# Feed-forward stage: integers read as the low 16 bits of rounded words, last batch's rows by ScalarE, first gates by token chunk, first down chunk in halves

## The chip, the cores and the metric

The kernel runs on one core of a Trainium2 chip. Its time is the device time of one launch, in microseconds (us). It uses TensorE (PE), VectorE (DVE), ScalarE (ACT), GpSimd (POOL) and the DMA queue of SyncE (SP).

## The reference, cut to what matters

x has 4 x 512 tokens of 256 values. An attention over a context comes first and is added to x; the change does not touch it. Then the feed-forward part is added, which quantises at every step with one scale for the whole tensor:

```python
def act_qdq(x):
    qmax = 2.0 ** (ACT_BITS - 1) - 1.0              # ACT_BITS = 16
    scale = jnp.maximum(jnp.max(jnp.abs(x)) / qmax, 1e-12)
    return jnp.clip(jnp.round(x / scale), -qmax - 1.0, qmax) * scale

def fixed_qdq_u16(x):
    scale = 1.0 / 65536.0
    return jnp.clip(jnp.round(x / scale), 0.0, 65535.0) * scale

x = act_qdq(x)                                      # x: rows normalised by mean and variance
up = act_qdq(x @ lpbq_dequant(w_up).T)              # 256 -> 768
gate = act_qdq(x @ lpbq_dequant(w_gate).T)
sig = fixed_qdq_u16(jax.nn.sigmoid(gate))
gate = act_qdq(gate * sig)
o = act_qdq(gate * up)
return o @ lpbq_dequant(w_down).T                   # 768 -> 256
```

## The kernel before, in words

All 2048 tokens lie along the free axis; the 768 hidden values are six chunks (OT = 6) of 128 partitions. So gates and ups are six tiles of 128 x 2048 each: G[:, o * TOK:...] and U[o] (U[4] and U[5] lie in a tile named `early`). yt[0] (in `xs`) and yt[1] hold the sigmoids in turn. The attention part ends at 743 us of the span; `build_ffn` (L982 on) is one block in which each engine runs a list of its own, held together by semaphores:

- Rows of the last batch: GpSimd makes rstd (L1206, L1208), VectorE normalises four blocks of rows into Y (L1265), TensorE transposes them (L1092), ScalarE takes them out (L1133). The other batches have been done earlier.
- `scale(i, ...)` (L1230) turns a maximum over a tensor into its quantising scale: a reduction on VectorE, a transpose and a broadcast on TensorE (`largest`, L1069), three small operations on VectorE. It ends with `sc_done`. Work given as `meanwhile` runs on VectorE inside it: the first item ahead of the wait for TensorE's transpose, the others ahead of the wait for its broadcast.
- An integer is made by adding MAGIC = 1.5 x 2^23 to x / scale (`rounded` on ScalarE, L1145; `tensor_scalar` on VectorE) and subtracting MAGIC again (`integers` on ScalarE, L1179; VectorE at L1303, L1308, L1347, L1357). After the addition the low 16 bits of the 32-bit word are the integer in two's complement.
- The quantised rows are split in a high and a low part for 32-bit matmuls (L1281, L1282), chunk by chunk of 512 tokens (`yq_done`). TensorE runs through GU_J (L1037), 24 gate jobs and 24 up jobs of 6 matmuls (L1104) over 512 tokens into six PSUM banks; ScalarE evacuates each (L1141) and VectorE takes its maximum (L1287, L1313).
- Gates: ScalarE makes the sigmoid (L1165) and rounds it; VectorE converts it (L1308), GpSimd multiplies it with the gate for o = 0 to 4 (L1212), VectorE for o = 5 (L1338), and VectorE takes maxima (L1317).
- Ups: after their scale ScalarE rounds all six and converts two; after the scale of the products (GS) G is rounded, by VectorE for o = 0 (L1350) and ScalarE for the rest; VectorE multiplies o = 0 to 3 (L1357), then GpSimd o = 4 and 5 (L1218), and VectorE takes six maxima (L1363).
- Down: eight jobs of 256 tokens. ScalarE rounds a chunk (L1195), VectorE splits it in high and low (L1381, L1383), TensorE runs 36 matmuls (L1125), VectorE adds the result to x (L1372), SyncE writes it.
- `whole(n)` (L1083) runs n matmuls whose result nobody uses, ahead of the gates and of the down jobs.

The rotation of engines is fixed by the tuples of L1052 to L1056.

## Time and profile before

| | us |
|---|---|
| median of 3 runs | 929.11 |
| lowest, highest | 926.85, 929.6 |
| the profiled execution, whole | 926.25 |
| its span, first to last instruction | 924.3 |
| busy: PE, DVE, ACT, POOL | 817.0, 676.7, 482.1, 590.5 |

Rows of the timeline give start and duration, engine, line, operation, tiles written and read, shape and count, and in brackets the idle time of the engine before the row with what ended it. Rows of the chain give start, duration and what stood last. The mean duration of an instruction overlaps the next one's start a little, so starts are compared where a pace is wanted.

### The profile page before, as it was taken

To read this page: it belongs to the slowest core of one execution; us is meant where nothing else is said; L and a number is where in the kernel's file an instruction comes from. 1 tells how busy PE (TensorE), PEld (TensorE's weight loads), DVE (VectorE), ACT (ScalarE), POOL (GpSimd) and SP (SyncE) were. 2 spreads that over 40 slices of the span, in tenths; PEclk is the share of its full clock that TensorE was granted. 3 is DMA by queue.
4 is the path that set the end of the run, shared out by engine and by line. 5 is a ranking of instruction groups with operands and counts; after the bars stand their busy time and mean duration, and the time that the engine had idled before them with its cause. 6 is when DMAs were issued, how large, how long until landed. Compare 5 with 4: busy or idle time off the path is not lost. (4 is left out here: it accounts for less than half of the span.)

```text
span 924.3 us, 12924 instructions
## 1 busy us (share of the span) xinstructions
PE 817.0 (88%) x4779; PEld 529.6 (57%) x4779; DVE 676.7 (73%) x783; ACT 482.1 (52%) x688; POOL 590.5 (64%) x349
## 2 busy tenths in 40 slices
PE   7799998999999989999998999999889869962088
PEld 4555655566555555655655565655545558752088
DVE  6855868766777687758757786878877475699975
ACT  5354565635355655544555635354438434798650
POOL 3569877677778676778878586789887600251300
PEclk9899999999999999999999999999999979995589
DMA  8110000001000100010000002000010000000002
GB/s 275 35 58 12 13 12 13 12 12 60 9 25 1 24 0 23 13 58 12 12 12 12 13 12 80 12 12 13 15 43 1 1 1 1 0 1 0 0 25 68
DMA packets 19405, 23.19 MB, mean 25 GB/s; under 512 B 3600, under 2 KB 13968, under 8 KB 19344
## 3 DMA queue, kind: packets, MB, share of 16 engines
q1 hardware_dynamic: 18112, 22.29, 8.3%
q8 instruction: 40, 0.66, 0.3%
q10 hardware_dynamic: 1232, 0.07, 0.1%
q14 instruction: 21, 0.17, 0.1%
HBM read 11.87 MB, written 2.10 MB: 15 GB/s over the span
## 5 line engine op out<-in xcount | busy, mean ns | idle before, releaser
L753 DVE TENSOR_REDUCE mx<-ring 128x2 f32<-128x1024 f32 x192 | 229.2, 1220 | 117.7 <-PE ring L457 117.7
L929 POOL TENSOR_TENSOR acc<-acc,prob 128x1024 f32<-128x1024 f32 x96 | 230.5, 2401 | 34.9 <-ACT prob L577 22.4
L577 ACT ACTIVATE prob<-ring 128x1024 f32<-128x1024 f32 x128 | 127.3, 1023 | 131.9 <-PE ring L478 131.9
L929 POOL TENSOR_TENSOR acc<-acc,xs 128x1024 f32<-128x1024 f32 x47 | 115.1, 2449 | 5.8 <-POOL acc L929 2.5
L478 PE MATMUL ring<-qh,kh 64*128 64x512 f32 x384 | 91.1, 470 | 16.9 <-DVE mx L753 16.6
L577 ACT ACTIVATE xs<-ring 128x1024 f32<-128x1024 f32 x64 | 63.9, 1026 | 62.1 <-PE ring L478 62.1
L478 PEld LDWEIGHTS ring<-qh,kh 64*128 64x128 f32 x384 | 36.1, 184 | 87.3 <-issue 38.1
L457 PE MATMUL ring<-kh,qh 64*128 64x512 f32 x384 | 79.1, 433 | 2.3 <-ACT kh L551 1.2
L478 PE MATMUL ring<-qh,kl 64*128 64x512 f32 x384 | 76.6, 394 | 0.0
L478 PE MATMUL ring<-ql,kh 64*128 64x512 f32 x384 | 76.3, 393 | 0.0
L913 POOL TENSOR_TENSOR kcos<-kcos,rot 128x512 f32<-128x512 f32 x32 | 41.1, 1285 | 52.7 <-DVE kh L745 52.7
L910 POOL TENSOR_TENSOR rot<-rot,cs 128x512 f32<-128x512 f32 x32 | 41.1, 1285 | 41.9 <-DMA rot<-early 41.8
L490 PE MATMUL O<-prob,early 128*64 128x512 f32 x256 | 59.8, 598 | 0.0
L490 PE MATMUL O<-prob,vals 128*64 128x512 f32 x256 | 59.8, 598 | 0.0
L1212 POOL TENSOR_TENSOR f_G<-f_G,xs 128x2048 f32<-128x2048 f32 x3 | 13.8, 4597 | 67.2 <-DVE xs L1308 67.2
L457 PEld LDWEIGHTS ring<-kh,qh 64*128 64x128 f32 x384 | 36.8, 189 | 31.6 <-DVE mx L753 8.5
L373 PE MATMUL ring<-wgh,wdh 128*128 128x512 f32 x90 | 39.4, 438 | 14.1 <-ACT prob L577 6.1
L770 DVE RECIPROCAL rinv<-J 128x512 f32<-128x512 f32 x15 | 50.2, 3347 | 0.0
L926 POOL TENSOR_TENSOR acc<-prob 128x1024 f32<-128x1024 f32 x16 | 38.2, 2386 | 12.9 <-ACT prob L577 10.4
L555 ACT ACTIVATE early<-ring 128x512 f32<-128x512 f32 x29 | 17.3, 598 | 51.2 <-PE ring L373 51.2
L915 POOL TENSOR_TENSOR kl<-kcos,kh 128x512 fp32r<-128x512 f32 x32 | 41.3, 1291 | 2.5
L1104 PE MATMUL f_bank<-f_yh,wgh 128*128 128x512 f32 x96 | 38.4, 400 | 4.2 <-ACT early L1141 2.0
(257 smaller groups left out, 2007.5 us busy)
## 6 DMA issues: line engine op xcount, KB each, us to landing
rot<-early SPq DMA_DIRECT2D x128, 64.0 KB, 2.0
toks<-in_ctx SPq DMA_DIRECT2D x8, 512.0 KB, 5.0
out<-xs SPq DMA_DIRECT2D x8, 256.0 KB, 2.1
xs<-in_x SPq DMA_DIRECT2D x1, 1536.0 KB, 14.8
vals<-in_L_xattn_Wkv SPq DMA_DIRECT2D x2, 512.0 KB, 9.6
toks<-in_L_ffn_w_gate SPq DMA_DIRECT2D x1, 768.0 KB, 5.1
toks<-in_L_ffn_w_up SPq DMA_DIRECT2D x1, 768.0 KB, 7.8
cs<-in_L_ffn_w_down SPq DMA_DIRECT2D x1, 768.0 KB, 4.6
```

The source lines that it names most:

```text
L373: mm = pe.matmul(out, a(k), c(k), start=i == 0, stop=i == len(steps) - 1)
L457: mm = pe.matmul(M[:, h * 512:(h + 1) * 512], qh[n % 2][s, qt * 128:(qt + 1) * 128], kh[n % 2][s, c * 512:(c + 1) * 512], start=True, stop ...
L478: mm = pe.matmul(S[:, h * 512:(h + 1) * 512], a[s, cols], c[s, :], start=i == 0, stop=i == 3)
L490: mm = pe.matmul(O[64 * h:64 * h + 64, :], vals[p // 2][:, kt, p % 2 * 128 + 64 * h:][:, 0:64], prob[t % NP][:, h * 512:(h + 1) * 512], st ...
L577: nc.scalar.activation(prob[t % NP], ring[TURN["T", n, kt] % 3][:, :], ACT.Exp).then_inc(exp_done, 1)
L753: dve.tensor_reduce(mx[:, :, qt, c], M[:, :].rearrange("p (h k) -> p h k", h=2), AX.X, ALU.max).then_inc(max_done, 1)
L770: dve.reciprocal(rinv[:, :], J[BANK[k]]).then_inc(job_done[BANK[k]], 1)
L910: pool.tensor_tensor(rot[i], rot[i], sin_s[:, i * NQ:(i + 1) * NQ], ALU.mult).then_inc(sin_done[i], 1)
L913: pool.tensor_tensor(kcos[i], kcos[i], rot[i], ALU.add).then_inc(k_full[i], 1)
L915: pool.tensor_tensor(lo, kcos[i], hi.bitcast(F32), ALU.subtract).then_inc(k_lo[i], 1)
L929: pool.tensor_tensor(acc[:, :], acc[:, :], prob[t % NP], ALU.add).then_inc(add_done, KT - end if kt == end else 1)
L1104: mm = pe.matmul(o[:, :], a[:, (kt * 2 + g) * FF + ot * 128:][:, 0:128], c[:, kt * TOK + n * 512:][:, 0:512], start=i == 0, stop=i == len( ...
```

## The change

Four edits in `build_ffn`:

1. The rows of the last batch are normalised by ScalarE, one by one, with scale rstd and a bias -mean x rstd for which GpSimd makes two more small operations. TensorE's transposes wait for one row at a time.
2. GU_J begins with the gate jobs of output chunks 0 and 1, token chunk by token chunk.
3. `integers(v, dt)` is a view: the low 16-bit half of each 32-bit word. VectorE's products (o = 5 of gate and sigmoid; o = 0 to 3 of gate and up) read it with steps of two and write 32-bit floats; ScalarE's last sigmoid reads it too. The conversions in front of them are gone. The sigmoid of o = 5 is rounded by VectorE alone. Ups 0 and 1 are rounded by VectorE inside the scale GS, 4, 5, 2, 3 by ScalarE. The last gate product now runs inside the scale of the ups, and its maximum before that of o = 4.
4. The first down chunk of 256 tokens is rounded and split in two halves of 128, and TensorE waits for each half.

```diff
@@ -13,6 +13,7 @@
 F32 = mybir.dt.float32
...
+I16, U16 = mybir.dt.int16, mybir.dt.uint16
@@ -1032,9 +1033,14 @@
         Y = G[:, 0:QT * D]
+        def integers(v, dt):
+            return v.bitcast(dt).rearrange("p (n two) -> p n two", two=2)[:, :, 0]
         YT_J = [("YT", i) for i in range(DK)]
-        GU_J = [("GU", g, o, n) for g in range(2) for o in range(OT) for n in range(TOK // 512)]
+        GU_J = [("GU", 0, o, n) for n in range(TOK // 512) for o in range(2)] + \
+            [("GU", g, o, n) for g in range(2) for o in range(2 * (1 - g), OT) for n in range(TOK // 512)]
         DN_J = [("DN", i) for i in range(TOK // 256)]
@@ -1050,10 +1056,13 @@
         ACT_GATES, POOL_PRODUCTS = (2, 4, 5), (0, 1, 2, 3, 4)
-        ROUND_UPS, ACT_UPS, DVE_UPS = (0, 1, 4, 5, 2, 3), (4, 5), (0, 1, 2, 3)
-        ROUND_LAST, POOL_LAST = (1, 2, 3, 4, 5), (4, 5)
+        ACT_UPS, DVE_UPS = (4, 5, 2, 3), (0, 1)
+        ROUND_LAST, POOL_LAST, DVE_LAST = (1, 2, 3, 4, 5), (4, 5), (0, 1, 2, 3)
         UPS_BESIDE = {0: (1,), 1: (2,), 2: (3,), 3: (4, 5), 4: (), 5: ()}
+        DOWN_PARTS = [(0, 128), (128, 128)] + [(256 * i, 256) for i in range(1, len(DN_J))]
@@ -1087,8 +1096,8 @@
             pe.wait_ge(cst, 4)
...
                 o = free(k)
-                pe.wait_ge(y_done, 1)
                 for t in range(QT):
+                    pe.wait_ge(y_done, t + 1)
                     mm = pe.transpose(o[:, t * 128:(t + 1) * 128], Y[:, t * D + k[1] * 128:][:, 0:128], ident[:, :])
...
             largest(Y_)
@@ -1116,18 +1125,23 @@
             for k in DN_J:
...
                 i = k[1]
-                pe.wait_ge(ohigh_done, i + 1)
                 for t in range(2):
+                    pe.wait_ge(ohigh_done, i + 2 if i else t + 1)
                     steps = [(yh, c, it) for it in range(OT) for c in (wdh, wdl)] + [(yl, wdh, it) for it in range(OT)]
                     for s, (a, c, it) in enumerate(steps):
-                        if a is yl and t == 0 and it == 0:
-                            pe.wait_ge(oparts_done, i + 1)
+                        if a is yl and it == 0:
+                            pe.wait_ge(oparts_done, i + 2 if i else t + 1)
                         mm = pe.matmul(o[:, t * D:(t + 1) * D], a[:, i % 2 * 2048 + it * 256 + t * 128:][:, 0:128],
...
         def _(act):
+            act.wait_ge(rstd_step, 4)
+            for t in range(QT):
+                at = NT - QT + t
+                nc.scalar.activation(Y[:, t * D:(t + 1) * D], xs[:, at, :], ACT.Identity, scale=rstd[:, at:at + 1],
+                                     bias=ts.bias[:, at:at + 1]).then_inc(y_done, 1)
             for k in YT_J:
@@ -1159,39 +1173,44 @@
                 evacuate(k)
...
             for o in range(OT):
-                act.wait_ge(gq_done, o + 1)
+                g = G[:, o * TOK:(o + 1) * TOK]
+                if o in POOL_PRODUCTS:
+                    act.wait_ge(gq_done, o + 1)
+                else:
+                    act.wait_ge(gm_done, ACT_GATES.index(o) + 1)
+                    g = integers(g, I16)
                 if o >= 2:
                     act.wait_ge(gs_done[o % 2], o // 2)
-                nc.scalar.activation(yt[o % 2][:, :], G[:, o * TOK:(o + 1) * TOK], ACT.Sigmoid,
-                                     scale=sc[:, GATE:GATE + 1]).then_inc(sig_done, 1)
+                nc.scalar.activation(yt[o % 2][:, :], g, ACT.Sigmoid, scale=sc[:, GATE:GATE + 1]).then_inc(sig_done, 1)
                 if o + 2 in ACT_GATES:
                     rounded(G[:, (o + 2) * TOK:(o + 3) * TOK], rs[:, GATE:GATE + 1]).then_inc(gm_done, 1)
-                act.wait_ge(sig_done, o + 1)
-                rounded(yt[o % 2][:, :], 65536.0).then_inc(sm_done, 1)
+                if o in POOL_PRODUCTS:
+                    act.wait_ge(sig_done, o + 1)
+                    rounded(yt[o % 2][:, :], 65536.0).then_inc(sm_done, 1)
                 for n in UPS_BESIDE[o]:
...
             act.wait_ge(sc_done, UP + 1)
-            for o in ROUND_UPS:
+            def floats(v):
+                return nc.scalar.activation(v, v, ACT.Identity, bias=magic[:, 1:2])
+            for o in ACT_UPS:
                 rounded(U[o], rs[:, UP:UP + 1]).then_inc(uq_done, 1)
-            def integers(v):
-                return nc.scalar.activation(v, v, ACT.Identity, bias=magic[:, 1:2])
-            for o in ACT_UPS:
-                act.wait_ge(uq_done, ROUND_UPS.index(o) + 1)
-                integers(U[o]).then_inc(ui_done, 1)
+            for o in POOL_LAST:
+                act.wait_ge(uq_done, ACT_UPS.index(o) + 1)
+                floats(U[o]).then_inc(ui_done, 1)
             act.wait_ge(sc_done, GS + 1)
...
                     act.wait_ge(gsm_done, n + 1)
-                    integers(g).then_inc(gsi_done, 1)
+                    floats(g).then_inc(gsi_done, 1)
             act.wait_ge(sc_done, OO + 1)
-            for i in range(len(DN_J)):
-                v = G[:, :].rearrange("p (o t) -> p o t", o=OT)[:, :, i * 256:(i + 1) * 256]
+            for c, m in DOWN_PARTS:
+                v = G[:, :].rearrange("p (o t) -> p o t", o=OT)[:, :, c:c + m]
                 nc.scalar.activation(v, v, ACT.Identity, scale=rs[:, OO:OO + 1], bias=magic[:, 0:1]).then_inc(oq_done, 1)
         @block.gpsimd
@@ -1206,6 +1225,9 @@
             pool.tensor_scalar(ve[:, n:NT], mv[:, n:NT, 1], EPS, None, ALU.add).then_inc(rstd_step, 1)
...
             pool.tensor_tensor(rstd[:, n:NT], ve[:, n:NT], negh[:, :], ALU.pow).then_inc(rstd_step, 1)
+            pool.tensor_scalar(ts.bias[:, n:NT], mv[:, n:NT, 0], -1.0, None, ALU.mult).then_inc(rstd_step, 1)
+            pool.wait_ge(rstd_step, 3)
+            pool.tensor_tensor(ts.bias[:, n:NT], ts.bias[:, n:NT], rstd[:, n:NT], ALU.mult).then_inc(rstd_step, 1)
             for o in POOL_PRODUCTS:
...
                 pool.wait_ge(sq_done, o + 1)
@@ -1214,7 +1236,7 @@
             for n, o in enumerate(POOL_LAST):
...
                 pool.wait_ge(gsi_done, n + 1)
-                pool.wait_ge(ui_done, ACT_UPS.index(o) + 1)
+                pool.wait_ge(ui_done, n + 1)
                 pool.tensor_tensor(g, g, U[o], ALU.mult).then_inc(og_done, 1)
         @block.vector
@@ -1261,10 +1283,6 @@
             link(dve.tensor_reduce(ts.ends[:, NT + n:2 * NT], xs[:, n:NT, :], AX.X, ALU.min))
...
             dve.wait_ge(var_done, 1)
-            for t in range(QT):
-                ins = dve.tensor_scalar(Y[:, t * D:(t + 1) * D], xs[:, n + t, :], mv[:, n + t, 0:1], rstd[:, n + t:n + t + 1],
-                                        ALU.subtract, ALU.mult)
-            ins.then_inc(y_done, 1)
@@ -1294,7 +1312,7 @@
             scale(GATE, part[:, 1, :], sc[:, Y_:Y_ + 1])
             ups = list(GU_J[half:])
-            def gate_integers(o):
+            def gate_floats(o):
                 g = G[:, o * TOK:(o + 1) * TOK]
...
                     dve.wait_ge(gm_done, ACT_GATES.index(o) + 1)
@@ -1302,10 +1320,15 @@
                     link(dve.tensor_scalar(g, g, rs[:, GATE:GATE + 1], MAGIC, ALU.mult, ALU.add))
                 dve.tensor_scalar(g, g, MAGIC, None, ALU.subtract).then_inc(gq_done, 1)
-            def sigmoid_integers(o):
+            def round_sigmoids(o):
                 sg = yt[o % 2][:, :]
-                dve.wait_ge(sm_done, o + 1)
-                dve.tensor_scalar(sg, sg, MAGIC + 65535.0, MAGIC, ALU.min, ALU.subtract).then_inc(sq_done, 1)
+                if o in POOL_PRODUCTS:
+                    dve.wait_ge(sm_done, o + 1)
+                    dve.tensor_scalar(sg, sg, MAGIC + 65535.0, MAGIC, ALU.min, ALU.subtract).then_inc(sq_done, 1)
+                else:
+                    dve.wait_ge(sig_done, o + 1)
+                    dve.tensor_scalar(sg, sg, 65535.0 / 65536.0, MAGIC / 65536.0, ALU.min, ALU.add).then_inc(sq_done, 1)
             def up_max(o):
@@ -1317,44 +1340,45 @@
-            gate_integers(0)
-            gate_integers(1)
+            gate_floats(0)
+            gate_floats(1)
             up_max(0)
             for o in range(OT - 1):
-                if o:
-                    gate_integers(o + 1)
-                sigmoid_integers(o)
+                if o and o + 1 in POOL_PRODUCTS:
+                    gate_floats(o + 1)
+                round_sigmoids(o)
                 for n in UPS_BESIDE[o]:
                     ins = up_max(n)
-                if o == OT - 2:
-                    scale(UP, part[:, 2, 0:OT], sc[:, Y_:Y_ + 1], (lambda: product_max(OT - 3),))
-                elif o:
+                if 0 < o < OT - 2:
                     product_max(o - 1)
...
                         link(ins)
-            sigmoid_integers(OT - 1)
-            dve.wait_ge(sq_done, OT)
             last = G[:, (OT - 1) * TOK:OT * TOK]
-            dve.tensor_tensor(last, last, yt[(OT - 1) % 2][:, :], ALU.mult).then_inc(gs_done[(OT - 1) % 2], 1)
-            product_max(OT - 2)
-            link(product_max(OT - 1))
+            def last_product():
+                round_sigmoids(OT - 1)
+                dve.wait_ge(sq_done, OT)
+                dve.tensor_tensor(last, integers(last, I16), integers(yt[(OT - 1) % 2][:, :], U16),
+                                  ALU.mult).then_inc(gs_done[(OT - 1) % 2], 1)
+            scale(UP, part[:, 2, 0:OT], sc[:, Y_:Y_ + 1], (lambda: product_max(OT - 3), last_product))
+            product_max(OT - 1)
+            link(product_max(OT - 2))
             link(dve.tensor_scalar(tmp[:, 3:4], sc[:, GATE:GATE + 1], 1.0 / 65536.0, None, ALU.mult))
-            def up_integers(o):
-                u = U[o]
-                dve.wait_ge(uq_done, ROUND_UPS.index(o) + 1)
-                link(dve.tensor_scalar(u, u, MAGIC, None, ALU.subtract))
-            scale(GS, part[:, 3, 0:OT], tmp[:, 3:4], (lambda: up_integers(0), lambda: up_integers(1)))
+            def round_ups(o):
+                link(dve.tensor_scalar(U[o], U[o], rs[:, UP:UP + 1], MAGIC, ALU.mult, ALU.add))
+            scale(GS, part[:, 3, 0:OT], tmp[:, 3:4], [lambda o=o: round_ups(o) for o in DVE_UPS])
             link(dve.tensor_scalar(G[:, 0:TOK], G[:, 0:TOK], rs[:, GS:GS + 1], MAGIC, ALU.mult, ALU.add))
-            for o in DVE_UPS:
-                g, u = G[:, o * TOK:(o + 1) * TOK], U[o]
-                if o >= 2:
-                    up_integers(o)
+            for o in DVE_LAST:
+                g = G[:, o * TOK:(o + 1) * TOK]
                 if o in ROUND_LAST:
                     dve.wait_ge(gsm_done, ROUND_LAST.index(o) + 1)
-                ins = dve.scalar_tensor_tensor(g, g, MAGIC, u, ALU.subtract, ALU.mult)
+                if o in ACT_UPS:
+                    dve.wait_ge(uq_done, ACT_UPS.index(o) + 1)
+                ins = dve.tensor_tensor(g, integers(g, I16), integers(U[o], I16), ALU.mult)
             ins.then_inc(o_done, 1)
...
             for o in range(OT):
@@ -1372,14 +1396,15 @@
-            for i in range(len(DN_J)):
-                v = G[:, :].rearrange("p (o t) -> p o t", o=OT)[:, :, i * 256:(i + 1) * 256]
-                h, lo = (a[:, i % 2 * 2048:][:, 0:OT * 256].rearrange("p (o t) -> p o t", o=OT) for a in (yh, yl))
-                dve.wait_ge(oq_done, i + 1)
+            for j, (c, m) in enumerate(DOWN_PARTS):
+                i = c // 256
+                v = G[:, :].rearrange("p (o t) -> p o t", o=OT)[:, :, c:c + m]
+                h, lo = (a[:, i % 2 * 2048:][:, 0:OT * 256].rearrange("p (o t) -> p o t", o=OT)[:, :, c % 256:c % 256 + m] for a in (yh, yl))
+                dve.wait_ge(oq_done, j + 1)
                 if i >= 2:
...
                 dve.tensor_scalar(h, v, MAGIC, None, ALU.subtract).then_inc(ohigh_done, 1)
-                dve.wait_ge(ohigh_done, i + 1)
+                dve.wait_ge(ohigh_done, j + 1)
                 dve.scalar_tensor_tensor(lo, v, MAGIC, h.bitcast(F32), ALU.subtract, ALU.subtract).then_inc(oparts_done, 1)
```

## Rows read from the trace of the kernel before

**Rows 1.** Chain of waits: start, duration, engine, tile, line, instructions.

```profile
839.20 4.08 ACT f_U L1145 x2
...
855.01 2.00 ACT f_G L1145
...
859.24 1.23 DVE f_U L1347
...
866.28 13.26 DVE f_part L1363 x6
...
881.42 5.02 PE f_bank L1085 x12
886.44 34.56 PE f_bank L1125 x288
```

**Rows 2.** Timeline of the last batch's rows: POOL, DVE, PE.

```profile
743.99 1.04 POOL L1208 TENSOR_TENSOR fb<-fb,f_negh 128x4 f32<-128x4 f32 x1
...
745.78 1.38 DVE L1265 TENSOR_SCALAR f_G<-xs,fb 128x256 f32<-128x256 f32 x4
...
747.31 1.94 PE L1092 MATMUL f_bank<-ident,f_G 128*128 128x128 f32 x8 [6.52 <-DVE f_G L1265]
749.04 0.42 PE L1072 MATMUL f_mrow<-ident,f_pmax 128*1 128x128 f32 x1
```

**Rows 3.** Small POOL operations and ACT's rows, elsewhere (ns minimum/median/maximum).

```profile
743.68 0.22 POOL L1206 TENSOR_SCALAR fb<-fb 128x4 f32<-128x4 f32 x1 [0.28 <-DVE fb L1258]
...
L899 POOL TENSOR_TENSOR lnt<-lnt x12: 198/200/620, 7.9 to 459.8; 128x4 f32<-128x4 f32 x12
...
101.18 2.08 ACT L615 ACTIVATE toks<-xs,lnt 128x256 f32<-128x256 f32 x4
```

**Rows 4.** Timeline of the gates: split chunk, gate job, evacuations.

```profile
757.63 0.69 DVE L1282 SCALAR_TENSOR_TENSOR f_yl<-early,f_yh 128x512 fp32r<-128x512 f32 x1
758.12 0.60 ACT L1141 ACTIVATE f_G<-f_bank 128x512 f32<-128x512 f32 x1 [0.76 <-PE f_bank L1104]
760.50 0.50 PE L1104 MATMUL f_bank<-f_yh,wgh 128*128 128x512 f32 x1 [0.48 <-DVE f_yl L1282]
...
763.60 0.60 ACT L1141 ACTIVATE f_G<-f_bank 128x512 f32<-128x512 f32 x1 [0.79 <-PE f_bank L1104]
...
789.43 0.60 ACT L1141 ACTIVATE f_G<-f_bank 128x512 f32<-128x512 f32 x1 [0.76 <-PE f_bank L1104]
```

**Rows 5.** Timeline of the gate products: POOL, DVE, ACT.

```profile
804.18 4.65 POOL L1212 TENSOR_TENSOR f_G<-f_G,xs 128x2048 f32<-128x2048 f32 x1 [59.15 <-DVE xs L1308]
807.11 2.80 DVE L1303 TENSOR_SCALAR f_G<-f_G 128x2048 f32<-128x2048 f32 x1
...
832.84 1.22 DVE L1303 TENSOR_SCALAR f_G<-f_G 128x2048 f32<-128x2048 f32 x1
...
834.10 2.00 ACT L1165 ACTIVATE f_yt<-f_G,f_sc 128x2048 f32<-128x2048 f32 x1 [1.86 <-DVE f_G L1303]
835.28 4.52 POOL L1212 TENSOR_TENSOR f_G<-f_G,xs 128x2048 f32<-128x2048 f32 x1 [4.46 <-DVE xs L1308]
...
838.51 0.22 DVE L1250 TENSOR_SCALAR f_sc<-f_mcol,f_tmp 128x1 f32<-128x1 f32 x1 [0.68 <-PE f_mcol L1074]
...
840.91 2.29 DVE L1338 TENSOR_TENSOR f_G<-f_G,f_yt 128x2048 f32<-128x2048 f32 x1
```

**Rows 6.** Timeline of the last products: DVE, ACT, POOL.

```profile
851.48 1.29 DVE L1350 TENSOR_SCALAR f_G<-f_G,f_rs 128x2048 f32<-128x2048 f32 x1
...
862.98 2.00 ACT L1179 ACTIVATE f_G<-f_G,f_magic 128x2048 f32<-128x2048 f32 x1
...
866.32 8.99 POOL L1218 TENSOR_TENSOR f_G<-f_G,early 128x2048 f32<-128x2048 f32 x2 [26.53 <-DVE f_G L1357]
```

**Rows 7.** Timeline (DVE) and windows (length, busy PE PEld DVE ACT POOL, clock) before the down jobs.

```profile
884.92 1.76 DVE L1383 SCALAR_TENSOR_TENSOR f_yl<-f_G,f_yh 128x1536 fp32r<-128x1536 f32 x1
...
885.00:886.00 1.00, 1.00 (x4) 0.81 (x3) 1.00 (x1) 1.00 (x2) 0.00 (x0) 0.59 0.00 0
```

More of the change, by code:

```diff
@@ L1174, in _ @@
             act.wait_ge(sc_done, UP + 1)
-            for o in ROUND_UPS:
-                rounded(U[o], rs[:, UP:UP + 1]).then_inc(uq_done, 1)
-            def integers(v):
+            def floats(v):
                 return nc.scalar.activation(v, v, ACT.Identity, bias=magic[:, 1:2])
             for o in ACT_UPS:
-                act.wait_ge(uq_done, ROUND_UPS.index(o) + 1)
-                integers(U[o]).then_inc(ui_done, 1)
+                rounded(U[o], rs[:, UP:UP + 1]).then_inc(uq_done, 1)
+            for o in POOL_LAST:
+                act.wait_ge(uq_done, ACT_UPS.index(o) + 1)
+                floats(U[o]).then_inc(ui_done, 1)
             act.wait_ge(sc_done, GS + 1)
```

## The prediction

> **What bounds the kernel now.** I read the chain of waits first, for it says which engine's work stood last in each stage, and then the timelines of those stages. The change touches only the feed-forward part, the last 181 us of a span of 924.3. Four bounds follow one another there. TensorE's matmuls set the pace of the gates, whose last chunk ScalarE takes out at 789.43 [rows 4]. Then ScalarE and VectorE share the elementwise work. From 839.20 to 857.0 the chain lies on ScalarE alone: six roundings of the ups, two conversions, one rounding of G. Then VectorE multiplies, and six maxima end at 879.5. At the end TensorE works through 12 idle-time matmuls (`whole`) and 288 of the down projection [rows 1]. A saving counts only in the stretch whose bound it shortens. All times below are on the clock of the kernel before; a gain in one stage moves the later ones as a block, for each stage starts from a single global maximum.
>
> **Part 1, the last batch's rows by ScalarE.** VectorE's four normalisations begin at 745.78 and take 1.38; TensorE's eight transposes begin only then, at 747.31, and take 1.94; the transpose of the maximum waits behind them on TensorE until 749.04 [rows 2]. In the new kernel GpSimd makes two more small operations after the power, which ends at 745.03: 0.22 like the one of L1206, and 0.20, the median of L899 [rows 3]. With some 0.08 ahead of each, and again ahead of ScalarE, that is a start at about 745.6. Four ScalarE operations of this form take 2.08 [rows 3], so the last row is there at 747.7, 0.55 later than VectorE's 747.16. But three transposes of the first bank are done by then, one behind each row. What remains after the last row is one and four more, and 1.94 for eight with 0.42 for a last one makes a pitch of 0.22. The maximum's transpose then starts at 747.7 + 0.15 + 5 x 0.22 = 748.95 instead of 749.04. **Gain 0.1.** Bounds: L899's slowest is 0.62 [rows 3], which would make it a loss of 0.3; a start 0.3 sooner is the best that leaves room for the two operations. I take 0.1, by the median. VectorE is freed of 1.38, worth nothing: its maximum waits for TensorE's queue.
>
> **Part 2, gates of the first two output chunks in token order.** Before, job n needs chunk n of the quantised rows. The pair of VectorE operations for a chunk takes 2.1 us, a job at the full clock less, so TensorE waits for chunks 2 and 3; chunk 3 lets its job begin at 760.50 [rows 4]. ScalarE's evacuations from 763.60 to 789.43 lie 19 jobs apart, 1.36 each. In the new order two jobs use each chunk. Job 1 needs chunk 0 only, job 2 (begins near 757.9) chunk 1, job 4 (760.6) chunk 2, complete at 758.3 [rows 4], job 6 (763.4) chunk 3, complete at 760.4. None waits any more. Job 1 was evacuated at 758.12; 22 more at 1.36 put the last at 788.03 instead of 789.43. **Gain 1.4.** Its bounds: 1.2 (only the difference of the starts of job 3, without its slower restart) to 1.4. VectorE is busy with chunks until 760.4 either way and works off one more waiting maximum, 0.65 us against a pitch of 1.36. ScalarE's own roundings end before the first evacuation, as before.
>
> **Part 3, integers read as the low 16 bits.** This removes conversions and moves the last product into the scale of the ups. Up to 832.84 no queue differs in a way that delays anything: ScalarE bounds, and the removed rounding of sigmoid 5 comes later. Then, on VectorE:
> - the conversion of gate 5 at 832.84 is gone. What follows comes 1.14 sooner: the scale's short reduction, which ended 0.68 ahead of 838.51 [rows 5], ends at 838.51 - 0.68 - 1.14 = 836.69;
> - now comes `last_product`, ahead of the scale that ScalarE waits for. Its sigmoid is there: even in the kernel before it ran from 834.10 for 2.00 [rows 5]; now it need not wait for the conversion. But GpSimd's fifth product, started 1.14 sooner, runs until 834.14 + 4.52 = 838.66 [rows 5]. A fast VectorE operation on a large SBUF tile does not run beside it: the one issued at 807.11 took 2.80 instead of 1.22 and ended 1.08 after GpSimd's product, which began at 804.18 and took 4.65 [rows 5]. So the sigmoid's rounding ends at 838.66 + 1.08 = 839.74;
> - the product itself I cost at the 2.29 of the product in 32 bits, so the next instruction starts 2.21 after it [rows 5], at 841.98, and from the scale's first instruction (838.51) to ScalarE's start (839.20) lies 0.69. The scale of the ups is there at 842.67, **3.47 later** than before.
>
> Behind that wait stand ScalarE's roundings of the ups. Before, eight operations filled 839.20 to 855.01, 15.81 us [rows 1]. Two roundings are gone, at 15.81 / 8 = 1.98 each. 15.81 - 3.96 = 11.85, and with the scale at 842.67 G's first rounding starts near 854.51, **only 0.50 sooner**. VectorE comes 0.45 sooner to its last maxima, pays twice 0.06 more because it rounds the first two ups (1.29, as the rounding of G [rows 6], for 1.23) and finishes its first product near 854.7, while G's second chunk is ready at 857.03 - 0.50 = 856.53 (855.01 + 2.00 was its rounding before [rows 1]). It waits 1.9 us there: ScalarE still bounds, and that 1.9 is the cover under which VectorE's two new roundings and the first product cost nothing.
>
> From 856.53 there are three products, without the two conversions that stood between them (1.23 each [rows 1]). 856.53 + 2 x 2.21 + 2.33 = 863.28, against 866.28 for the start of the six maxima [rows 1]. **Gain 3.0.** Next in line is GpSimd, which makes products 4 and 5 from ScalarE's converted chunk. That conversion ended at 862.98 + 2.00 [rows 6]; now at 864.48, later than VectorE's end, so GpSimd starts at 864.55 and is through 8.99 later [rows 6], at 873.54. The sixth maximum wants it at 863.28 + 5 x 2.21 = 874.33. It is in time by 0.8, and the whole 3.0 arrives.
>
> **The price that the trace does not show** is the product that reads 16-bit words in steps of two. Nearest rows: the 32-bit product, 2.29, and the one-input operation on the same size, 1.22 in its quick form [rows 5]. Five such products run; the first of the last four is covered. If each took d more, the scale of the ups and three products on the path would be late: 4d, and the rest of the case follows. I take d = 0, because one element is produced per step of 32 bits in either form. The upper end is GpSimd's 4.5 for the same size, d = 2.2. ScalarE's one 16-bit sigmoid lies in an idle time of 8 us. The Trainium skill, "VectorE: DVE Perf Modes", section "What auto-detection actually checks", allows a product the double rate only where every tensor is 16-bit with a step of one; here the step is two and the output 32-bit, so by that page d = 0, and reading it as merely "16-bit inputs" would give the quick case below. The same skill, "SBUF — State Buffer", section "Who interferes with whom", says that an operation in a two-port mode and one of GpSimd exclude each other for their whole length, which is what the 2.80 shows; were they only to share, the time would be that of the third rival.
>
> **Part 4, the first down chunk in halves.** VectorE has the high part of chunk 0 at 884.9 and the low part at 886.6 [rows 7]; TensorE is busy with `whole` from 881.42 to 886.44 and goes straight on [rows 1], needing the low parts only 12 matmuls of 0.12 later. Smaller halves would be ready near 883.7, and TensorE could not take them. **Gain 0**, and no cost: chunk 1 is needed 4.3 us after 886.44. `whole` runs at the lower level of 1.2 GHz (5.02 / 12 = 0.42 for a matmul), and the granted clock is still 0.59 of full in the mean of 885 to 886 [rows 7]. Where it rises in the new timing is open; if three of the twelve ran at the other level, it would be 0.6 either way.
>
> **Sum:** 0.1 + 1.4 + 3.0 + 0 = 4.5. The profiled execution took 926.25 with a span of 924.3, so its like would take 921.8 with a span of 919.8. The median of the three runs is 929.11, 2.9 above the profiled one; from it the forecast is **924.6**. A measurement of this kernel can tell about 0.3%, 2.8 us, from no change.
>
> **Rivals.**
> 1. *16-bit reads are slow* (the other side). With d = 2.2 the last product delays the scale of the ups by 2.2, VectorE becomes the bound (the first of the last four products starts at 852.5 + 2.2, and 854.7 + 4 x 4.4 = 872.3 is the start of the maxima, 6 later than before), and the gains of parts 1 and 2 leave a loss of 4.5: 933.6. It loses from d = 1.1 on (4d = 4.5). Against it: the 32-bit product already reads every word. Chance 0.05.
> 2. *16-bit reads are quick*, 1.22: the last four products end 5.6 sooner than before, but GpSimd then ends near 872.4 and holds the sixth maximum by 0.8. Gain 4.8 in part 3, 6.3 in all: 922.8. Chance 0.06.
> 3. *The sigmoid's rounding is not held by GpSimd*: the scale of the ups comes 1.84 sooner (the rounding ends 1.22 after 836.69), all of it on the path, and GpSimd's last pair follows ScalarE by as much: 922.7. Against it stands the 2.80. Chance 0.06.
> 4. *Part of the gain doesn't arrive*: GpSimd's small operations take 0.6, the clock rises 0.6 late in the gates or the down stage, the margin of 0.8 at the sixth maximum fails because GpSimd starts late. Half the sum is left, about 2.2: 926.9. Chance 0.15.
> 5. Forecast as worked, 923.2 to 926: 0.68.
>
> The range reaches from the quick cases to the fourth: 921.8 to 927.6, which also takes in the 2.75 us between the three runs of before. The first rival is left out, and a part of the tails. Faster by over 0.3% (below 926.3): the forecast, both quick cases and a little of the fourth, less some scatter, 0.79. Within 0.3%: 0.15. Slower: 0.06.
>
> **What would show it.** The profile after should have a 16-bit product of 2.29; the sigmoid's last rounding near 3.1 long; ScalarE's first rounding of the ups about 2 us later than before, in spite of the earlier gates (839.20 + 3.47 - 1.5); no wait of TensorE for VectorE between gate jobs; GpSimd's last pair released by ScalarE, not VectorE; and the down projection starting directly behind `whole`. The prediction is wrong if the products take over 3.4, if the transposes start after 747.4, or if the last maximum waits for GpSimd.

## The result and the profile after

The changed kernel takes **923.55 us** (median of 8 runs, 921.27 to 925.71) against 927.03 for the kernel before (8 runs, 926.5 to 929.89): a ratio of 0.9953, 95% interval 0.9935 to 0.997, or 3.5 us less. Forecast were 924.6 and 4.5 us less. The profiled execution took 923.49 with a span of 921.7, where 919.8 was forecast. Run once more beside later experiments it gave 0.9963 (0.9944 to 0.9981), 923.25 against 927.18, and a profile with a span of 919.7.

The starts of the same events in the three profiles show where the time lies. Each line is the time since the line above, from start to start:

| stretch of the feed-forward part, us | before | after | after, again |
|---|---|---|---|
| first variance to ScalarE's rounding of the rows | 7.75 | 7.64 | 7.66 |
| to the last gate evacuation | 38.54 | 37.38 | 36.55 |
| to the last up evacuation | 38.29 | 39.89 | 38.34 |
| to VectorE's conversion of the fifth sigmoid (o = 4) | 6.26 | 5.12 | 5.12 |
| to the start of the six maxima | 32.30 | 30.41 | 30.40 |
| to the last operation of the last scale | 15.63 | 15.63 | 15.64 |
| to the last residual | 39.12 | 38.77 | 38.68 |
| sum | 177.89 | 174.84 | 172.39 |

The attention part ahead of it runs the same instructions in all three. It ended (first variance) at 743.14, 743.53 and 743.96, and between 741.98 and 746.12 in all fourteen profiles of this study. That is a scatter of 4 us that no edit made, and the reason why sizes below come from stretches of the profile and not from medians.

Part 1 and the gates, timeline of the kernel after (start, duration, engine, line, operation), to be held against [rows 2] and [rows 4]:

```profile
745.50 0.25 POOL L1228 TENSOR_SCALAR fb<-fb 128x4 f32<-128x4 f32 x1
745.83 0.20 POOL L1230 TENSOR_TENSOR fb<-fb 128x4 f32<-128x4 f32 x1
...
746.07 2.07 ACT L1143 ACTIVATE f_G<-xs,fb 128x256 f32<-128x256 f32 x4 [6.83 <-POOL fb L1230]
...
749.32 0.42 PE L1081 MATMUL f_mrow<-ident,f_pmax 128*1 128x128 f32 x1
...
757.24 0.60 ACT L1155 ACTIVATE f_G<-f_bank 128x512 f32<-128x512 f32 x1 [0.31 <-PE f_bank L1113]
...
788.55 0.60 ACT L1155 ACTIVATE f_G<-f_bank 128x512 f32<-128x512 f32 x1 [0.76 <-PE f_bank L1113]
```

The maximum's transpose starts 5.79 after the first variance (743.53) where it was 5.90. From the first gate evacuation to the last lie 31.31, 23 times 1.36: TensorE waits for no chunk.

The last up jobs, timeline of TensorE in the kernel after:

```profile
821.42 0.39 PE L1113 MATMUL f_bank<-f_yl,wgh 128*128 128x512 f32 x1
823.80 0.50 PE L1113 MATMUL f_bank<-f_yh,wgh 128*128 128x512 f32 x1 [1.99 <-ACT early L1155]
824.13 0.40 PE L1113 MATMUL f_bank<-f_yh,wgl 128*128 128x512 f32 x1
824.37 0.39 PE L1113 MATMUL f_bank<-f_yl,wgh 128*128 128x512 f32 x1
824.60 0.47 PE L1113 MATMUL f_bank<-f_yh,wgh 128*128 128x512 f32 x1
824.87 0.63 PE L1113 MATMUL f_bank<-f_yh,wgl 128*128 128x512 f32 x1
825.29 0.63 PE L1113 MATMUL f_bank<-f_yl,wgh 128*128 128x512 f32 x1
```

Behind a wait of 1.99 us for ScalarE the starts lie 0.33 and then 0.23 to 0.27 apart, and from 824.87 on 0.42: the granted clock goes from 1.00 to 0.50, from 2.4 to 1.2 GHz. The windows (last three numbers: clock, share of DMA, GB/s) show it:

```profile
823.00:824.00 1.00, 0.20 (x1) 0.21 (x2) 1.00 (x1) 1.00 (x3) 0.04 (x1) 1.00 0.00 0
824.00:825.00 1.00, 1.00 (x5) 0.79 (x5) 1.00 (x2) 1.00 (x3) 0.00 (x0) 0.88 0.00 0
825.00:826.00 1.00, 1.00 (x4) 0.80 (x3) 0.93 (x2) 1.00 (x4) 0.66 (x1) 0.50 0.00 0
```

ScalarE and VectorE wait for these matmuls, and the conversion of the fifth sigmoid comes 1.6 late. This fall is in none of the forecast's steps, and it is absent from the profile before and from the repeat. The same wait stands in the timeline of TensorE in the kernel before, and its twelve last matmuls take 3.03 instead of 4.62:

```profile
824.67 0.50 PE L1104 MATMUL f_bank<-f_yh,wgh 128*128 128x512 f32 x1 [1.97 <-ACT early L1141]
```

The products, timelines of POOL, DVE and ACT in the kernel after, against [rows 5] and [rows 6]:

```profile
834.86 4.50 POOL L1234 TENSOR_TENSOR f_G<-f_G,xs 128x2048 f32<-128x2048 f32 x1 [4.96 <-DVE xs L1327]
...
837.34 3.10 DVE L1331 TENSOR_SCALAR f_yt<-f_yt 128x2048 f32<-128x2048 f32 x1
840.48 2.29 DVE L1361 TENSOR_TENSOR f_G<-f_G,f_yt 128x2048 f32<-128x2048 int16 x1
...
843.38 4.08 ACT L1159 ACTIVATE early<-early,f_magic,f_rs 128x2048 f32<-128x2048 f32 x2 [8.53 <-DVE f_rs L1274]
...
857.24 6.69 DVE L1381 TENSOR_TENSOR f_G<-f_G,f_U 128x2048 f32<-128x2048 int16 x3 [1.76 <-ACT f_G L1159]
863.97 13.25 DVE L1387 TENSOR_REDUCE f_part<-f_G 128x1 f32<-128x2048 f32 x6
...
865.33 9.00 POOL L1240 TENSOR_TENSOR f_G<-f_G,early 128x2048 f32<-128x2048 f32 x2 [25.97 <-ACT f_G L1196]
```

The product that reads 16-bit words in steps of two takes 2.29, as in 32 bits. The sigmoid's rounding stands under GpSimd's product until 839.36 and ends 1.08 later. VectorE still waits 1.76 for ScalarE ahead of the second product, and GpSimd's last pair is now released by ScalarE.

The down stage, TensorE in the chain of waits of the kernel after, against [rows 1]:

```profile
879.11 4.69 PE f_bank L1094 x12
883.79 34.55 PE f_bank L1134 x288
```

The 288 matmuls of the down projection follow straight behind the idle-time ones, which took 0.33 less than before (5.02) because nearly two more of them ran at the upper clock.

### The profile page after: what moved, and what is told of

It reads as the page before. It is cut to its first block and busy times, and to the rows that moved or that the text cites. A ratio compares the mean times of both kernels' runs of the same rounds, so it can differ in the third digit from the quotient of the medians.

```text
span 921.7 us, 12922 instructions
## 1 busy us (share of the span) xinstructions
PE 817.1 (89%) x4779; PEld 530.1 (58%) x4779; DVE 674.2 (73%) x778; ACT 478.8 (52%) x690; POOL 590.5 (64%) x351
## 5 line engine op out<-in xcount | busy, mean ns | idle before, releaser
L458 PEld LDWEIGHTS ring<-kh,qh 64*128 64x128 f32 x384 | 36.8, 188 | 31.2 <-DVE mx L754 8.4
```

What stands on the lines that cost most here:

```text
L458: mm = pe.matmul(M[:, h * 512:(h + 1) * 512], qh[n % 2][s, qt * 128:(qt + 1) * 128], kh[n % 2][s, c * 512:(c + 1) * 512], start=True, stop ...
```

## The experiments

**1. Parts 1 and 2 alone** (the kernel before with the new GU_J and the rows by ScalarE, edits as in the change).

> The kernel before with parts 1 and 2 alone (rows of the last batch by ScalarE, first gates by token chunk). Theory (each part pays by itself what the stages show; what is missing from the 4.5 us is TensorE's clock, which fell during the last twelve up matmuls and cost 1.6): from the last batch's variances (BATCH_NORM_AGGREGATE) to the last gate evacuation 45.0 us instead of 46.3, and the clock may fall in the last up jobs as in the changed kernel, since their pace is the same; time 1.3 us below before without that fall, unchanged with it. Rival (the 16-bit part makes the clock fall): here the twelve matmuls take 3.0 us in every profile, and the time is 1.3 us below.

Measured: 926.27 (12 runs) against 927.7, ratio 0.9991 (0.9978 to 1.0005). From the first variance to the last gate evacuation 44.20 instead of 46.29, of which 0.10 is part 1; the rest of the feed-forward part is as before, the twelve last up matmuls took 3.07, and its sum is 175.69, 2.2 less. The attention part ended 2.0 later in this profile. So the parts pay 2.1 by the profile, more than the 1.3 expected (its clock was up before the first gate matmul, see the part on the prediction); the medians cannot tell it from no change. One profile without the fall decides nothing between the theories.

**2. The 16-bit integers alone** (the change with the other three parts undone).

> The changed kernel with parts 1, 2 and 4 undone: only the 16-bit integers and the moved last product remain. Theory: from the rounding of the fifth sigmoid to the start of the six last maxima 30.4 us, as in the changed kernel; 3.0 us below before in this stretch and in the time. Rival (part 3 gains less by itself, and the gates' 1.3 us carried it): under 2.2 us.

Measured: 924.22 against 927.7, ratio 0.9965 (0.9953 to 0.9978), 3.5 less. From the conversion of the fifth sigmoid to the maxima 30.40, and with the stretch ahead of it 35.52 instead of 38.56: 3.04. Part 3 carries its 3.0 alone.

**3. The last product behind the scale of the ups.**

```diff
-            scale(UP, ..., (lambda: product_max(OT - 3), last_product))
+            scale(UP, ..., (lambda: product_max(OT - 3),))
+            last_product()
```

> The changed kernel with the last product of the gates taken out of the scale of the ups and put behind it. Theory (the moved product delays the scale for which ScalarE waits, and that delay took most of what the removed roundings gave): the scale of the ups 4.6 us sooner, ScalarE then waits for the scale of the products instead, G's first rounding ends 2.5 us sooner, the six maxima begin 2.5 us sooner, time 2.5 us below the changed kernel. Rival (VectorE is the bound there, the order doesn't matter): no change, since VectorE has the same work.

Measured: 921.74 against 927.7, ratio 0.9941 (0.9925 to 0.9958), 6.0 less where the change had 3.5 and 3.9. From the fifth sigmoid to the maxima 27.98 instead of 30.41. DVE and ACT in its timeline:

```profile
836.76 1.66 DVE L1331 TENSOR_SCALAR f_yt<-f_yt 128x2048 f32<-128x2048 f32 x1
...
850.59 8.90 DVE L1382 TENSOR_TENSOR f_G<-f_G,f_U 128x2048 f32<-128x2048 int16 x4
```
```profile
836.76 4.08 ACT L1159 ACTIVATE early<-early,f_magic,f_rs 128x2048 f32<-128x2048 f32 x2 [3.94 <-DVE f_rs L1274]
...
849.26 8.05 ACT L1159 ACTIVATE f_G<-f_G,f_magic,f_rs 128x2048 f32<-128x2048 f32 x4 [0.66 <-DVE f_rs L1274]
```

ScalarE starts the ups 5.22 behind the fifth sigmoid instead of 9.82, then waits 0.66 for VectorE, and VectorE's four products follow one another. The bound has changed sides; 2.4 of 2.5 arrived. Here the clock fell in the last up jobs too (4.62 for twelve).

**4. TensorE's waits in the up jobs filled.**

```diff
             for k in GU_J:
+                for i in range({("GU", 1, 4, 2): 6, ("GU", 1, 5, 2): 8}.get(k, 0)):
+                    pe.matmul(mrow[:, :], wgh[:, 0:128], wgl[:, 0:512], start=True, stop=True)
                 o = free(k)
```

> The changed kernel with 6 and 8 idle-time matmuls on TensorE (into a bank nobody reads) in its two waits for ScalarE ahead of up jobs 18 and 22; they last 1.4 and 1.8 us and fit the waits of 1.5 and 2.0. Theory (the clock fell behind the second wait, because TensorE had stood still): the last twelve up matmuls take 2.8 to 3.1 us instead of 4.6, the last evacuation comes 1.6 sooner, the span of the profile near 919.8, and the runs, which lay between 921.3 and 925.7, gather near 921.5. Rival (the clock falls by chance and waits don't matter): the runs stay spread over 4 us with a median near 923.5.

Measured: 923.07 (922.63 to 924.53) against 927.7, ratio 0.9959 (0.9946 to 0.9973). The twelve took 3.03, the feed-forward part 173.16. The stretch is as expected, the gathering of the runs near 921.5 is not: the median says nothing different from the change alone.

**5. The change once more.**

> The changed kernel once more, on one chip with the next three. Theory (the clock's fall in the last up matmuls comes and goes with the phase in which the attention part ends, which moved by up to 3 us between profiles of identical attention code): the feed-forward part from its first variance to the last residual 173.2 us with the twelve last up matmuls in 3.0 us, or 174.8 with 4.6; time 3 to 4 us below before. Rival (the fall belongs to the changed kernel): 4.6 us again.

Measured: the time above; the twelve took 3.05. So the fall does not come in every execution of the change. Of ten profiles without filled waits four show it (the change, experiments 3, 7 and 12), each with 4.62 for the twelve; of four with filled waits (4, 8, 9, 10) none, with 3.03 or 3.04.

What sorts the ten is the time from the clock's rise at the start of the gates to the start of the twelve. The windows of the change and then of the repeat (clock third from the end) put the rise at 756.50 and at 754.34:

```profile
756.00:757.00 1.00, 1.00 (x4) 0.80 (x4) 0.97 (x3) 0.93 (x2) 0.00 (x0) 0.75 0.00 0
```
```profile
754.00:755.00 1.00, 0.90 (x3) 0.38 (x2) 0.96 (x3) 1.00 (x2) 0.00 (x0) 0.83 0.00 0
```

The twelve start at 823.80 and 823.44, 67.3 and 69.1 behind it. In the four profiles with the fall this time is 67.29 to 67.94, in the six without it 68.55 to 69.10. The four with filled waits lie at 67.26 to 67.89, on the side on which all four unfilled ones fell, and none of them fell: filling the waits kept the clock up. The rise itself came anywhere from 0.9 us ahead of the first gate matmul to 1.9 behind it; in the new gate order the four profiles in which it came ahead (experiments 1, 5, 6 and 11) have no fall. The two profiles with the old gate order (before, experiment 2) had a late rise too, but the waits between their first gate jobs put the twelve 68.55 and 68.85 behind it. So part 2 may be what lets the fall come in executions with a late rise. No run tests that; the sorting was found after the runs, and its reason is not shown. Nor is it shown which of the two waits counts, the one of 1.5 or the one of 2.0, as all four fill both.

**6. TensorE kept warm through the maxima.**

```diff
             whole(12)
+            pe.wait_ge(o_done, 1)
+            whole(22)
+            whole(22)
             largest(OO)
-            whole(12)
+            whole(10)
```

> The changed kernel with 44 idle-time matmuls on TensorE behind the last products, while VectorE takes the six maxima, and 10 instead of 12 behind the last scale. Theory (the halves of part 4 gave nothing because TensorE was still working through its idle-time matmuls at the lower clock): the clock is at its upper level when the scale comes, the first down matmul starts when the first half's high part is there, 2.0 us behind the last scale instead of 4.0; from the last scale to the last residual 36.7 us instead of 38.8; time 2 us below the changed kernel. Rival (the clock falls in the short pauses of the scale, or the idle matmuls delay the scale): no gain or a loss up to 2.

Measured: 922.5 against 927.18, ratio 0.9958 (0.9944 to 0.9972), indistinguishable from the change beside it. In the profile the last scale comes 0.3 sooner, the end follows it after 38.17 instead of 38.68. TensorE in its timeline, and the windows:

```profile
862.14 12.71 PE L1094 MATMUL f_bank<-wgl,wgh 128*128 128x512 f32 x44 [8.11 <-DVE f_G L1384]
875.87 0.27 PE L1081 MATMUL f_mrow<-ident,f_pmax 128*1 128x128 f32 x1 [1.02 <-DVE f_pmax L1261]
876.58 0.38 PE L1083 MATMUL f_mcol<-f_one,f_ones 1*128 1x1 f32 x2 [0.45 <-DVE f_one L1267]
876.89 4.01 PE L1094 MATMUL f_bank<-wgl,wgh 128*128 128x512 f32 x10
```

The upper clock was there for the scale (0.38 for the broadcast, 0.58 in the change) and was lost behind two pauses of 1.02 and 0.45. The rival named this.

**7. The same with the first down chunk whole.**

> The previous kernel with part 4 undone: first down chunk whole. Theory: with TensorE ready early the halves are on the path; the high part of a whole chunk is there 3.0 us behind the last scale, so 37.7 us from the last scale to the last residual, 1.0 more than with halves. Rival (halves never matter, ScalarE's extra instruction eats the gain): the same as with halves within 0.2.

Measured: 922.25 against 927.18, ratio 0.9951 (0.9934 to 0.9968); 38.24 from the last scale to the end, against 38.17. Equal, because in both TensorE was still at its ten slow matmuls (4.0 and 4.1 us) when the chunk was there: the condition of the theory was not met.

**8. Experiments 3, 4 and 6 together.**

> The changed kernel with the last product behind the scale of the ups, idle-time matmuls in TensorE's two waits for ScalarE and the idle-time matmuls during the maxima. Theory: 2.5 from the first, 0 to 1.6 from the second, 2.0 from the third; feed-forward part 168.6 us, time 4.5 to 6 us below the changed kernel and 8 to 9.5 below before. Rival (they share a cover, for instance the sixth maximum then waits for GpSimd): under 3 us below the changed kernel.

Measured: 918.61 against 927.18, ratio 0.9915 (0.9896 to 0.9935); 8.6 less than before, inside the 8 to 9.5 expected, and 4.6 less than the change beside it. The feed-forward part took 169.55 where 168.6 was expected, 2.8 less than in the repeat of the change. The product's place gives 2.4; the warm clock again only 0.5 behind the scale.

**9. Four more idle-time matmuls, so that the pause of 1.0 closes** (24 and 24 instead of 22 and 22).

> The kernel of e8_all with 48 instead of 44 idle-time matmuls during the maxima, so that TensorE's pause of 1.0 us ahead of the last scale closes. In e6_warm and e8_all the clock fell 1.3 us after that pause and the ten matmuls behind the scale took 3.9 us. Theory (the pause made it fall): the ten take 2.3 to 2.6 us, the first down matmul starts when the first half is there, from the last scale to the last residual 36.7 us instead of 38.2, feed-forward part 168.1 us. Rival (the shorter pause of 0.45 us inside the scale is enough, or the light load of two small matmuls): 38.2 us as before.

Measured: **917.28** against 926.72, ratio 0.9896 (0.9877 to 0.9914), the fastest version of the study, 9.4 us below before. TensorE in its timeline:

```profile
862.66 13.85 PE L1094 MATMUL f_bank<-wgl,wgh 128*128 128x512 f32 x48 [6.88 <-DVE f_G L1387]
876.39 0.27 PE L1081 MATMUL f_mrow<-ident,f_pmax 128*1 128x128 f32 x1
877.11 0.38 PE L1083 MATMUL f_mcol<-f_one,f_ones 1*128 1x1 f32 x2 [0.45 <-DVE f_one L1269]
877.41 2.57 PE L1094 MATMUL f_bank<-wgl,wgh 128*128 128x512 f32 x10
880.06 0.36 PE L1139 MATMUL f_bank<-wdh,f_yh 128*128 128x256 f32 x1
```

The ten now take 2.57, the end follows the scale after 36.92, the feed-forward part is 168.77 (36.7 and 168.1 were expected). A pause of 0.45 alone did not bring the clock down here; with 1.0 ahead of it it fell in experiments 6 and 8, 1.8 us (not 1.3) behind the end of the longer pause.

**10. Experiment 9 with the first down chunk whole.**

> e9_all_48 with part 4 undone (first down chunk whole). Theory: 37.7 us from the last scale to the last residual, 1.0 more than with halves, if the clock holds; if the clock falls in both, the same within 0.2, since TensorE is then still at its idle-time matmuls. Rival (halves never matter): the same with the clock up.

Measured: 918.72 against 926.72, ratio 0.9911 (0.9894 to 0.9929); 38.25 from the last scale to the end, 1.33 more. TensorE waits where in experiment 9 it went on:

```profile
874.17 2.57 PE L1094 MATMUL f_bank<-wgl,wgh 128*128 128x512 f32 x10
877.86 0.36 PE L1139 MATMUL f_bank<-wdh,f_yh 128*128 128x256 f32 x1 [1.12 <-DVE f_yh L1412]
```

So part 4 is worth 1.3 once TensorE is warm and free, and nothing in the change as it stands.

**11 and 12. Four instead of twelve idle-time matmuls behind the last scale**, with halves and with the whole chunk.

```diff
             largest(OO)
-            whole(12)
+            whole(4)
```

> The changed kernel with 4 instead of 12 idle-time matmuls behind the last scale, nothing else. Theory (the matmuls behind the scale are the cover that hides the halves): TensorE is free 1.3 us behind the scale, the first half is there after 1.95, the first down matmuls run at the lower clock until it rises some 4 us behind the scale; about 9 of them are done by then: from the last scale to the last residual 37.7 us instead of 38.7. Rival (pauses keep the clock down longer): 39 to 41 us.

> e11_few_halves with part 4 undone. Theory: the high part is there 3.0 us behind the scale, 1.0 later, so five matmuls fewer run at the lower clock: 38.2 us, 0.5 more than with halves. Rival (halves never matter): equal. If TensorE's longer pause delays the clock's rise, more than 39.

Measured: 924.51 and 924.21 against 926.72, ratios 0.9966 (0.995 to 0.9983) and 0.997 (0.9957 to 0.9983); 38.93 and 39.46 from the last scale to the end. TensorE in the timeline with halves:

```profile
877.71 2.08 PE L1094 MATMUL f_bank<-wgl,wgh 128*128 128x512 f32 x4
880.35 0.55 PE L1134 MATMUL f_bank<-wdh,f_yh 128*128 128x256 f32 x1 [0.57 <-DVE f_yh L1406]
880.70 0.42 PE L1134 MATMUL f_bank<-wdl,f_yh 128*128 128x256 f32 x1
```

The halves are worth the 0.5 expected, but the level is 1.2 above the expectation, and 0.2 above the change: the real matmuls start sooner and at the lower clock (288 in 36.8 instead of 34.6). The granted clock rose 6.7 and 6.6 us behind the last scale, where it had been 3.2 in the change and 3.0 in its repeat, so the condition of the rivals, a longer pause that keeps the clock down, was met. What `whole(12)` takes from the start it gives back in clock.

## Why the prediction was right or wrong

- **Sum.** 4.5 us were forecast for the feed-forward part; 3.05 are in the first profile and 5.50 in the repeat, 3.5 and 3.9 between the medians. Neither profile holds the forecast sum. In the first, a step that was missing took 1.6 and part 2 gave 0.24 less than its term; in the repeat part 2 gave 0.6 more; and the down stage gave 0.35 and 0.44 where nothing was forecast. That the time came within 1.1 us of 924.6 was partly luck: the base was the median of three runs, 929.11, and over eight runs it is 927.03. A base 2.1 too high and a gain 1.0 too large stood on opposite sides.
- **Part 1** (0.1): 0.11. The two small operations took 0.25 and 0.20, ScalarE's four 2.07, and the transposes ran one behind each row.
- **Part 2** (1.4, bounds 1.2 to 1.4): mis-sized. Taken from ScalarE's first rounding of the rows to the last gate evacuation it was 1.16 in the first profile, 1.99 in the repeat and in experiment 1. No wait for a chunk was left, as forecast: from the first evacuation to the last 31.31 instead of 32.67, 1.36 less. But the first came 0.20 later behind the roundings, for ScalarE waited 0.31 for TensorE. What I had not let vary is the clock at the start: in the repeat the first gate matmul already ran at the upper level, in the first profile the first four did not. TensorE's first two gate matmuls in the kernel after, and then in its repeat:

```profile
754.75 0.79 PE L1113 MATMUL f_bank<-f_yh,wgh 128*128 128x512 f32 x1
755.34 0.63 PE L1113 MATMUL f_bank<-f_yh,wgl 128*128 128x512 f32 x1
```
```profile
755.20 0.50 PE L1113 MATMUL f_bank<-f_yh,wgh 128*128 128x512 f32 x1 [0.30 <-DVE f_yl L1300]
755.53 0.39 PE L1113 MATMUL f_bank<-f_yh,wgl 128*128 128x512 f32 x1
```

  The bounds should have held that.
- **Part 3, up to the fifth sigmoid.** "Up to 832.84 no queue differs in a way that delays anything" is the step that failed for the profile: the clock fell behind TensorE's wait of 2 us, and the last up matmuls, not ScalarE, set the pace for 1.6 us. The queues were as read; the wait was in the trace of before too (1.97), without a fall behind it. With the waits filled, in experiment 4 and in 8 to 10, the step holds.
- **Part 3, from there on** (3.0): 3.03, and 3.04 by itself in experiment 2. The terms came out one by one: the rounding under GpSimd's product 3.10, the product 2.29 (d = 0), the scale of the ups 9.82 behind the fifth sigmoid where 842.67 - 832.84 = 9.83 was forecast, VectorE's wait 1.76 instead of 1.9, GpSimd in time. The rule of the Trainium skill, "VectorE: DVE Perf Modes", section "What auto-detection actually checks", asks for a step of one in every tensor, and the trace agrees with 2.29; the Trainium skill, "SBUF — State Buffer", section "Who interferes with whom", has an operation in a two-port mode and one of GpSimd exclude each other, and the trace agrees with 3.10. Rivals 1, 2 and 3 fall with these two rows.
- **The delay of 3.47 to the scale of the ups** was named as what took most of the removed roundings. Experiment 3 shows it: out of the scale, the same product gives 2.4 more.
- **Part 4** (0, "no cost", hidden by `whole`): right, and experiments 9 and 10 show what is under the cover, 1.3. The allowance of 0.6 for the place where the clock rises held the 0.35 and 0.44 sooner of the two profiles of the change, and the 0.46 and 0.13 later of experiments 3 and 4, whose code is the same from the last scale on.
- **Rival 4** had the right kind of cause, the clock, but as a late rise and not as a fall in the middle of a stage.

## What to carry to other kernels

Before a conversion is taken off an engine, follow what is moved into the gap: here the removed conversions gave 3.0, and one product put inside a scale that another engine waits for kept 2.4 more from coming. Where TensorE runs at its upper clock and waits for others, idle-time matmuls that fit exactly into the wait are worth trying, and splitting the first block of a stage pays only when TensorE is free at that moment (here 1.3 at the upper clock, 0.5 at the lower, nothing behind idle-time matmuls that were still running). When identical code scatters by more than the edit's effect, compare stretches between the same two events, look at more than one profile, and sort the profiles by where the clock rose ahead of the stretch: that parted four slow cases from six that looked alike.

## What the runs showed of the hardware

- TensorE's granted clock can fall from 2.4 to 1.2 GHz behind a wait as short as 2.0 us (one of 1.5 lies 7.7 us ahead of it) in a stage in which it is otherwise busy (4.62 instead of 3.03 for twelve matmuls), in some executions and not in others: in the four profiles in which the wait ended 67.3 to 67.9 us behind the clock's rise, in none of the six with 68.55 to 69.10, and in none of the four with 67.3 to 67.9 whose waits were filled. It can fall also behind two pauses of 1.0 and 0.45 us in a row, in all three profiles with them (experiments 6 to 8). With the pause of 1.0 closed it held, in both (9 and 10).
- A VectorE product that reads the low half of 32-bit words as int16 or uint16 in steps of two costs the same 2.29 for 2048 elements as the 32-bit product, and the conversion comes free with it. ScalarE's sigmoid over such a view took 1.99 instead of 2.00.
- A VectorE rounding or conversion of 2048 elements that stood under a GpSimd product ended 1.08 or 1.09 us after it, in all 28 such rows of the fourteen profiles.
- The same attention code ended up to 4.1 us apart between profiles.
